# A graph and expert layer on one core: the first group's aggregation projected early, weight splits spread over its experts, half the row statistics on ScalarE

### What does this kernel compute?

```python
xn = layernorm(x)
# graph convolution over the edges (src, dst); its own loop is added once more
deg = segment_sum(1, dst) + 1
norm = rsqrt(deg)[src] * rsqrt(deg)[dst]
h = xn @ W.T
gnn = a * xn + (1 - a) * (segment_sum(h[src] * norm, dst) + b)
# linear attention, one matrix for all nodes
q, k, v = split(xn @ w_qkv + b_qkv)          # 8 heads of 32
kv = einsum("hnd,hne->hde", ln(k), ln(v)) / N
ret = einsum("hnd,hde->hne", q, kv) + xn
mix = gelu(ret @ w1 + b1) @ w2 + b2 + xn
x = x + gnn + mix
# 8 experts, all of them for every node, one weight per expert and node
z = layernorm(x)
w = softmax(z @ Wr + br)
h = relu(bn(z @ W1[e] + b1[e]))
h = relu(bn(h @ W2[e] + b2[e]))
out = x + sum_e w[e] * (h @ Wo[e] + bo[e])
```

### What does the change do?

- Statistics: the mean and the variance of the rows in quarters 2 and 3 are no longer taken by the vector engine (`bn_stats`, `bn_aggr`) but by ScalarE, a pass for the sums and one for the squares. The loop over one-hot chunks of the vector engine is written out.
- First group: its input rows and the first part of the transposed rows are loaded at turn 17 of the key-value loop. The low parts of the small weights are made in that loop. The aggregation of its four tiles is transposed, cut and projected between the steps of the mixing weights, into banks of its own, and added to `x1`; the gelu side is projected and added afterwards.
- Expert weights: those of expert 0 have buffers of their own and are split before the first group, 1 and 2 ahead of the group loop, 3 to 7 one by one in the loop over the experts of group 0, which is taken out of the hardware loop.

```diff
@@ scalar @@
-            for i in range(4):
-                act.wait_ge(S["ln_var"], 7 * i + 7)
-                act.activation(T["rstd"][...], T["mv"][...], ACT.Sqrt, ...)
-                ...
+            def row_sums(i):
+                for t in range(7 * i, 7 * i + 7):
+                    act.activation(T["sq"][:, 0:D], x_all[:, t, :], ACT.Copy, accum_out=T["sums"][:, t, 0:1])
+            def row_squares(i):
+                for t in range(7 * i, 7 * i + 7):
+                    act.activation(T["sq"][:, 0:D], x_all[:, t, :], ACT.Square, bias=T["nmean"][:, t:t + 1],
+                                   accum_out=T["sums"][:, t, 1:2])
+            for i in range(2):
+                ...
+                normalize(i)
+            for i in (2, 3):
+                row_sums(i)
+            for i in (2, 3):
+                row_squares(i)
+                ...
+            for i in (2, 3):
+                normalize(i)
...
             def group(g, prepare, ahead):
                 for e in range(1, EXP - 1):
+                    if alone(g) and e < 6:
+                        weights_high(e + 2)
                     if prepare and e in (1, 3, 5):
                         agg_low(q * TG + (e // 2 + 1))
                     expert_relu(0, g, e + 1)
@@ vector @@
             row_scales(1)
-            row_stats(2)
             one_hots(3, 1)
-            row_scales(2)
-            row_stats(3)
             one_hots(4, 0)
-            row_scales(3)
-            with dve.Fori(2, NCH // 2 - 1) as i:
-                one_hots(i * 2 + 1, 1)
-                one_hots(i * 2 + 2, 0)
-            one_hots(NCH - 1, 1)
+            for c in range(5, NCH):
+                one_hots(c, c % 2)
+                if c in (7, 9):
+                    negate_means(2 if c == 7 else 3)
+                if c in (13, 16):
+                    row_scales(2 if c == 13 else 3)
...
+            agg_cut(0, 0)
+            agg_own(0, 1, ags[:, 1, :])
             # gains and biases of the experts, then rT, rb (mixing weights)
+            add_agg(0)
+            agg_cut(0, 1)
+            agg_own(0, 2, ags[:, 2, :])
+            weights_low(0)
             # wms low, cm
+            add_agg(1)
+            agg_cut(0, 2)
+            agg_own(0, 3, ags[:, 3, :])
+            add_agg(2)
+            agg_cut(0, 3)
             mlp(0)
-            for t in range(TG):
-                if t < 2:
-                    agg_own(0, t + 1, ags[:, t + 1, :])
-                residual(0, t)
-                ...
-                for e in ((), (), (1,), (2, 3))[t]:
-                    weights_low(e)
+            add_agg(3)
+            residual(0, 0)
+            residual(0, 1)
+            scales(0, 0)
+            ...
             def group(g, prepare, ahead):
                 for e in range(1, EXP - 1):
+                    if alone(g) and e < 6:
+                        weights_low(e + 2)
@@ tensor @@
             agg(TG, 0)
+            agg_transpose(0, 0)
             # rT
+            project_agg(0)
+            agg_transpose(0, 1)
             # wm
+            project_agg(1)
+            agg_transpose(0, 2)
             ...
-            agg_transpose(0, 0)
             mlp(0)
+            project_agg(2)
+            agg_transpose(0, 3)
+            agg(TG, 1)
+            project_agg(3)
             for t in range(TG):
-                project(0, t)
-                if t == 1:
-                    agg(TG, 1)
-                if t < TG - 1:
-                    agg_transpose(0, t + 1)
+                project_mlp(t)
```

More of the change, by code:

```diff
@@ L164, in build @@
         bs = sb("bs", [P, 2, 2, D], f32)
+        x1 = sb("x1", [P, TG, D], f32)
+        ag1 = sb("ag1", [P, D], f32)
+        ag2 = sb("ag2", [P, D], f32)
+        aT = sb("aT", [128, 2, 2, P], f32r)
         t2 = sb("t2", [128, 2, GN], f32)
@@ L185, in build, with hi_of, lo_of, base_of @@
         wT = sb("wT", [96, P], f32r)
-        whi = sb("whi", [128, EXP, 3, 2, D], f32r)
+        whi0 = sb("whi0", [128, 3, 2, D], f32r)
+        wlo0 = sb("wlo0", [128, 3, 2, D], f32r)
+        whi = sb("whi", [128, EXP - 1, 3, 2, D], f32r)
         with ExitStack() as raw:
-            wraw = sb("wraw", [128, EXP, 3, 2, D], f32, raw)
-        wlo = sb("wlo", [128, EXP, 3, 2, D], f32r)
+            wraw = sb("wraw", [128, EXP - 1, 3, 2, D], f32, raw)
+        wlo = sb("wlo", [128, EXP - 1, 3, 2, D], f32r)
         t1 = sb("t1", [128, 2, GN], f32)
         h1 = sb("h1", [128, 2, 2, GN], f32r)
+        with ExitStack() as early:
+            bs0 = sb("bs0", [P, 2, 2, D], f32, early)
         h2 = sb("h2", [128, 2, 2, GN], f32r)
+        def hi_of(e):
+            return whi0[:, :, :, :] if e == 0 else whi[:, e - 1, :, :, :]
+        def lo_of(e):
+            return wlo0[:, :, :, :] if e == 0 else wlo[:, e - 1, :, :, :]
+        def base_of(q, t, i):
+            if alone(q) and t > 1:
+                return bs0[:, t - 2, i, :]
+            return bs[:, t % 2, i, :]
         B = [ctx.enter_context(nc.psum_tensor(f"bank{i}", [128, 512], f32)) for i in range(8)]
@@ L270, in mt_of @@
             return B[t % 2][:, 0:2 * P] if alone(q) else MT
-        def mp_of(q, t):
-            return B[5][:P, 0:D] if alone(q) and t % 2 else MP
+        PA = [B[4 + t % 2][:P, 0:D] for t in range(TG)]
+        PX = [B[2 + t][:P, 0:D] for t in range(TG)]
         def mt_count(q, at):
@@ L329, in _ @@
                 load_window(t)
[L330 to L335, removed]
             def load_base(t, k):
@@ L347, in load_xg, with load_first @@
                              xnT_d[ds(q * TG, TG), :, :].rearrange("t p n -> p t n")).then_inc(S["xg_in"], 16)
-            sp.sem_inc(S["out_sent"], 1)
[L351 to L358, removed]
+            def load_first():
+                sp.wait_ge(S["xc_out"], 16)
+                sp.wait_ge(S["own_out"], 64)
+                sp.wait_ge(S["bo_lo"], 1)
+                sp.wait_ge(S["fb_over"], 1)
+                for t in range(TG):
+                    for i, part in ((0, xc_d), (1, self_d)):
+                        sp.dma_start(base_of(0, t, i), part[t * P:t * P + P, :]).then_inc(S[f"bs_in{t}"], 16)
+                for k in range(XT):
+                    sp.wait_ge(S[f"xT_out{k}"], 16)
+                load_xg(0)
+            for t in range(NT):
+                sp.wait_ge(S["xT_lo"], t + 1)
+                sp.dma_start(xnT_d[t, :, :], xT[:, t % XT, :, :, :].rearrange("p h c n -> p (h c n)").bitcast(f32))\
+                    .then_inc(S[f"xT_out{t % XT}"], 16)
+                if t + 4 < NT:
+                    load_window(t + 4)
+                if t == BASE_TURN:
+                    load_first()
+            sp.sem_inc(S["out_sent"], 1)
             def group_loads(q, tiles):
@@ L364, in group_loads @@
                     load_base(q * TG + (t + 2), t % 2)
+            for t in range(2):
+                sp.wait_ge(S["bs_used"], t + 1)
+                load_base(TG + t, t)
             sp.wait_ge(S["g_ps"], 2)
+            for k in range(XT):
+                sp.wait_ge(S[f"xT_out{k}"], 16 * (NT // XT))
             load_xg(1)
-            group_loads(0, TG)
             ov = out_d.rearrange("(g t p) d -> g p t d", t=TG, p=P)
@@ L557, in agg_low, with weights_high, agg_high @@
                     .then_inc(S["alo_ready"], 1)
+            def weights_high(e):
+                act.wait_ge(S[f"w_in{e}"], 16)
+                if e == 0:
+                    act.wait_ge(S["own_out"], 64)
+                act.activation(hi_of(e), wst[:, :, :, :] if e == 0 else wraw[:, e - 1, :, :, :],
+                               ACT.Copy).then_inc(S["w_hi"], 1)
+            def agg_high(q, t):
+                if alone(q):
+                    after(act, "pa_ps", t)
+                else:
+                    after(act, "mp_ps", q * 8 + t if t else q * 8 - 4)
+                act.wait_ge(S["mt_ps"], (mt_count(q, A_AT[t]) if t else a0_count(q)) + 1)
+                act.activation(aT[:, 0, :, :], MT.rearrange("p (c n) -> p c n", c=2), ACT.Copy)\
+                    .then_inc(S["mt_hi"], 1)
             for t in range(NT + 2):
@@ L565, in _ @@
                     agg_low(EVAC_TURNS[t])
+                if t == WREST_TURN - 2:
+                    for w, o, m in ((wgT, O_WT, D), (w2s, O_W2, D), (wrs, O_WR, EXP)):
+                        act.activation(w[:, 0, :, :], wsm[:, :, o:o + m], ACT.Copy).then_inc(S["wrest_hi"], 1)
                 if 1 <= t <= NT:
                     kv_square(t - 1)
-            for w, o, m in ((wgT, O_WT, D), (w2s, O_W2, D), (wrs, O_WR, EXP)):
-                act.activation(w[:, 0, :, :], wsm[:, :, o:o + m], ACT.Copy).then_inc(S["wrest_hi"], 1)
+            weights_high(0)
+            agg_high(0, 0)
+            agg_high(0, 1)
             act.wait_ge(S["wm_ps"], 1)
@@ L648, in load_weights @@
             def load_weights(e):
-                act.dma_start(wraw[:, e, :, :, :], wffn_d[:, e, :, :, :]).then_inc(S[f"w_in{e}"], 16)
```

(196 more changed lines are left out.)

99 lines of the change are left out of this document (43 added, 56 removed).

### Where does the old version spend its time?

One profiled execution on the slowest core, in us unless ns is written; L12 is line 12 of the kernel. 1 busy time (PEld: TensorE's weight loads), 2 busy tenths in 40 slices (PEclk: granted clock), 3 DMA queues, 4 the chain that ended last, 5 costly groups with the idle time before them and its releaser, 6 DMA issues.

```text
span 848.9 us, 14009 instructions
## 1 busy us (share of the span) xinstructions
PE 759.8 (90%) x4490; PEld 694.5 (82%) x4490; DVE 527.5 (62%) x1163; ACT 426.2 (50%) x692; POOL 494.6 (58%) x492
## 2 busy tenths in 40 slices
PE   2654899966599999999999999999999999999996
PEld 1542677745489999999999999999999999988995
DVE  6988676755756565656655665656555656554453
ACT  3516233315655556545555456555555555554552
POOL 4106777772157777777677777777777777300000
PEclk9999999968689999999999999999999999999998
DMA  9907566557433335333443335333543334100000
GB/s 250 367 11 212 177 179 177 169 165 240 165 110 106 106 109 159 109 116 107 122 130 110 112 112 158 108 105 91 164 117 107 109 104 121 56 0 23 2 1 22
DMA packets 53563, 104.10 MB, mean 123 GB/s; under 512 B 13818, under 2 KB 36826, under 8 KB 53335
## 3 DMA queue, kind: packets, MB, share of 16 engines
q0 software_dynamic: 22624, 61.96, 25.4%
q1 hardware_dynamic: 29895, 36.20, 13.5%
q10 hardware_dynamic: 1008, 5.51, 1.8%
HBM read 87.55 MB, written 19.29 MB: 126 GB/s over the span
## 4 chain that ended last, share of the span: by engine, by line
PE 75%; POOL 9%; DVE 6%; issue 5%; DMA 3%; ACT 2%; SPq 0%; DVEq 0%; ACTq 0%; POOLq 0%; PEldq 0%
PE bank L1324 11%; POOL G L437 8%; PE bank L1429 7%; PE bank L1430 6%; PE bank L1431 6%; PE bank L1397 5%; PE bank L1398 5%; PE bank L1399 5%; PE bank L1411 5%; PE bank L1412 5%; PE bank L1417 5%; PE bank L1488 2%; PE bank L1490 2%; PE bank L1489 2%; PE bank L1453 1%
## 5 line engine op out<-in xcount | busy, mean ns | idle before, releaser
L437 POOL DMA_INDIRECT G<-table_d,win x448 | 472.1, 1054 | 186.3 <-issue 140.7
L599 ACT ACTIVATE t<-bank,bnbi,bnsc 128x448 f32<-128x448 f32 x224 | 156.0, 722 | 142.9 <-PE bank L1417 71.0
L1047 DVE TENSOR_TENSOR h<-t,h 128x896 fp32r<-128x896 f32 x112 | 121.9, 1093 | 169.6 <-ACT h L609 168.9
L609 ACT ACTIVATE h<-t 128x896 fp32r<-128x896 f32 x112 | 105.7, 951 | 68.1 <-PE bank L1431 67.9
L1429 PE MATMUL bank<-whi,h 128*112 128x256 f32 x448 | 129.7, 290 | 3.8 <-DVE acc L1149 3.8
L1430 PE MATMUL bank<-wlo,h 128*112 128x256 f32 x448 | 128.5, 287 | 0.0
L1431 PE MATMUL bank<-whi,h 128*112 128x256 f32 x448 | 128.3, 286 | 0.0
L1324 PE MATMUL bank<-G,oh 128*112 128x512 f16 x448 | 114.8, 400 | 4.5 <-DMA G<-table_d,win 4.3
L1324 PEld LDWEIGHTS bank<-G,oh 128*112 128x112 f16 x448 | 100.6, 283 | 7.3 <-DMA G<-table_d,win 5.2
L1397 PE MATMUL bank<-x2T,whi 128*128 128x448 f32 x224 | 89.3, 398 | 0.9 <-DVE x2T L1081 0.9
L1149 DVE SCALAR_TENSOR_TENSOR acc<-bank,wn,acc 112x256 f32<-112x256 f32 x196 | 81.6, 475 | 8.9 <-PE bank L1431 8.9
(11 more groups left out here) (228 smaller groups left out, 1301.5 us busy)
## 6 DMA issues: line engine op xcount, KB each, us to landing
G<-table_d,win POOLq DMA_INDIRECT x448
xnT_d<-xT SPq DMA_DIRECT2D x28, 224.0 KB, 2.6
xg<-xnT_d SPq DMA_DIRECT2D x7, 896.0 KB, 5.4
wraw<-wffn_in ACTq DMA_DIRECT2D x7, 768.0 KB, 6.2
x_all<-x_in SPq DMA_DIRECT2D x4, 784.0 KB, 12.1
self_d<-xn SPq DMA_DIRECT2D x4, 784.0 KB, 12.0
xc_d<-x_in SPq DMA_DIRECT2D x1, 3136.0 KB, 19.7
bs<-xc_d SPq DMA_DIRECT2D x28, 112.0 KB, 2.2
```

The source lines that it names most:

```text
L437: pool.indirect_dma_start(G[:, u, s, :], None, table_d, bass.IndirectOffsetOnAxis(ap=win[:, t, u * US + s, 0:1], axis=0),).then_inc(S[f"ga ...
L599: act.activation(buf[:, c, :], banks[c][:, 0:GN], ACT.Relu, bias=bnbi[:, l, e, c:c + 1], scale=bnsc[:, l, e, c:c + 1]).then_inc(S[name + " ...
L1047: dve.tensor_tensor(hi[:, 1, :, :], buf[:, :, :], hi[:, 0, :, :].bitcast(f32), ALU.subtract)\
```

### How long did it take before?

| | before |
|---|---|
| median of 3 runs | 849.54 us |
| profiled execution | 850.6 us, span 848.9 us |
| TensorE (PE) | 759.8 us busy, 90% |
| VectorE (DVE) | 527.5 us, 62% |
| ScalarE (ACT) | 426.2 us, 50% |
| GpSimd (POOL) | 494.6 us, 58% |
| chain that ended last | PE 75%, POOL 9%, DVE 6%, issue 5%, DMA 3%, ACT 2% |

### Faster or slower?

The edit saved 2.3% of the run time.

The changed kernel takes 828.39 us (median of 4 runs, 827.22 to 832.16) against 849.4 us before (median of 4): a ratio of 0.9766, 95% interval 0.9741 to 0.9791, so 2.3% faster, which is 20 us by the ratio and 21 us between the medians. Its profiled execution took 829.42 us, with a span of 827.7 us.

The account below looks back on a forecast made before the run. Limits: the vector engine up to the table build, one group's serial preparation, then a full TensorE. Sum: 849.5 - 5 (start) - 11 (preparation) + 3 (splits in the first full group) = 836.5 us, range 828 to 845.

Parts of the forecast that it names:

- What sets the time: After the first group's preparation: TensorE is full, 20.00 us busy in a 20 us stretch, so an earlier start shortens the kernel.
- The preparation: First group's aggregation to the first full group: 57.8 us shrinks to an estimated 46.5, a gain of 11 us.
- The mixing weights: In the first group's preparation: they come perhaps 1 us later, as the vector engine serves the aggregation between their steps.
- The splits: Expert weight splits in the first group's preparation: 1.15 + 1.76 us on the chain leave it.
- What the first full group pays: Six expert splits inside or just ahead of that group: 0.5 us of TensorE wait each, 3 us given back.
- The start: Up to the count: 5.9 us of statistics leave the vector engine, 1 us charged for ScalarE, gathers about 5 us earlier.
- The forecast slower case: Six splits each stop TensorE 2.9 us, clock falls, key-value product loses 5 us: near 856 us; chance of slower 0.04.

### Why was the prediction right in its direction and too small in its size?

The main cause is the early projection of the aggregation side in the first group, with the order of its norms that goes with it. With these alone put back, the changed kernel took 847.97 us (ratio to before 0.9958); with them kept, and the splits, the statistics and the loads all back in their places, it took 835.17 us (0.9823), against 828.39 us (0.9766) for the whole change.

- **What sets the time.** The prediction said that from the first full group on TensorE is full, so that bringing this group forward shortens the kernel. That held: the group starts 25.3 us earlier (234.50 to 209.21 us), and the kernel is 21.2 us shorter in span; 5.2 us are given back in that group, and the rest of the kernel differs by 1.1 us.

- **The preparation.** This is the stretch from the first group's aggregation to the first full group. It was estimated to shrink from 57.8 to 46.5 us, 11 us in all: 12 from the projections and splits, less 1 for mixing weights that come later. It shrank to 36.3 us, by 21.5. This is the term that was mis-sized most. The estimate took the splits (1.15 + 1.76 us on the chain) off and shortened the projections, but it did not add up the waits around each tile. Before, TensorE waited in this stretch 8.8 us for a tile's own aggregation, 1.6 us for its cut and 6.1 us for the norm's cut behind the splits; after, none of these stand in its list of waits. From the gelu's matmuls to the first layer the time fell from 31.9 to 16.1 us, and from there to the first full group from 11.6 to 7.8 us, as the next group's first aggregation is now added ahead of the first expert's cut and the softmax. One of the waits before also held a load of rows into a buffer that another tile had freed (2.1 us on the chain); with the projection put back and these loads early, the stretch from the gelu's matmuls to the first layer still took 29.4 us.

- **The mixing weights.** From the aggregation to the gelu's matmuls the changed kernel took 1.9 us less (12.4 in place of 14.3), where 1 us more was expected. Two things differ there: before, TensorE waited 2.6 us for the first tile's aggregation and its transposes stood ahead of the gelu's matmuls, and the granted clock was 0.62, against 1.00 after (the aggregation's eight matmuls took 1.89 in place of 3.77 us). The charge itself was about right: with the projection put back this stretch took 11.55 us, 0.9 us less than in the changed kernel.

- **The splits.** The prediction took them as a part of the chain that is freed. Alone they are worth nothing: the kernel before with only the splits moved took 850.88 us (ratio 1.0016, 0.999 to 1.0042), its preparation 0.8 us shorter and its first full group 2.9 us longer. The 2.3 us that it gained ahead of the first layer were mostly lost again behind it, where TensorE's granted clock was 0.50 (0.65 before). In the rebuilt order the splits count: with them put back ahead of the first full group, the preparation is 7.3 us longer, that group 6.2 us shorter, and the kernel takes 835.28 us. The chain then goes through three splits on ScalarE (1.37 or 1.38 us each) and one on the vector engine (1.76 us); in the kernel before it went through one on each (1.15 us, a piece of an instruction that takes ScalarE 1.47 us in all, and 1.76 us).

- **What the first full group pays.** 3 us of waits were charged, 0.5 us for each of six splits. The five traces with splits inside this group all show 2.8 or 2.9 us of waits, and the three with the splits ahead of it none of these, so the sum was right. How it was made up was not: the waits are two, 1.8 us for the vector engine behind a split and 1.0 or 1.1 us for gathered rows. The group became 5.2 us longer (93.0 to 98.2 us) because TensorE was also busy 2.3 us longer for the same matmuls, at a granted clock of 0.94 in place of 0.96. In the changed kernel with late loads, with the old statistics and with the old projection the group took 95.2, 94.9 and 95.1 us, at a granted clock of 0.97.

- **The start.** 5 us were expected from taking 5.9 us of statistics off the vector engine. The prediction saw ScalarE's idle space, but gave its 28 passes and what follows them only 1 us of cost. They cost 0.42 us (sums) or 0.51 us (squares) each plus 0.19 us to read the accumulator, and filled ScalarE from 23.77 to 40.5 us. The vector engine did finish its one-hot chunks 4.4 us earlier, but the count was copied out at 51.80 in place of 53.45 us, as ScalarE had the last quarter's rows and two conversions to do ahead of it. It began that quarter 1.54 us late, behind the vector engine, which had stood 2.54 us waiting for constants from GpSimd; so both engines are on the way to the count. From the first row statistics to the copy of the count, the four traces with the new statistics took 41.2 to 41.6 us and the two with the old ones and the same written-out loop 42.3 us: 0.6 to 1.1 us came of the change. At the preparation nothing of it can be shown: it starts between 172.9 and 179.4 us in the traces with the new statistics, and between 174.3 and 176.7 us in those with the old. The 3.8 us by which it starts earlier in the changed kernel's trace lie within that spread. With the statistics back on the vector engine the kernel took 831.09 us (0.9794, 0.9752 to 0.9835), which these runs cannot tell from the whole change.

For ScalarE's pass the Trainium skill (ScalarE: Activation LUTs, What ACT_TABLE_LOAD costs) states 280 ns + 0.833 ns an element with a pointer as bias and 186 ns + 0.833 ns with scale and bias in the instruction; for 256 elements these would be an estimated 493 and 399 ns. The trace agrees within 4%, at 507 and 415 ns. The accumulator read is an instruction of its own there, of 186 ns.

The range of 828 to 845 us held the 828.39 us, at its edge, and in part by luck: an expected start that was 4 us too large took back part of a preparation that was 10 us too small. The forecast slower case, in which each split holds TensorE up for 2.9 us and the clock falls, came only in small: TensorE was busy for 95.30 of the 98.17 us of that group, at a granted clock of 0.94.

### What carries over to other kernels?

In a stretch where one unit of work goes through all engines in turn, count the waits of the engine that is full afterwards, tile by tile, and ask for each which of its inputs were there long before; here the aggregation's rows were ready before the gelu's side, and projecting them in the shadow of the mixing weights, with the norms one after another behind, was worth 14.8 us of the preparation (51.1 us with this put back, 36.3 with it). Work that is moved out of such a stretch gains as far as the engine that does it sets the pace there: the same weight splits were worth 0.8 us of the preparation in the old order and 7.3 us in the new. And work that is taken off a full engine must be priced on the one that takes it, instruction by instruction, together with what stands behind it in that engine's order: of 5.9 us of statistics taken off the vector engine, 0.6 to 1.1 us were gained at the count.

The Trainium skill (Perfetto Trace Analysis, Optimization Strategy) advises to find the gaps of the engine, to ask what blocks it, and to make that start sooner, and to interleave regimes with different limits. This case's trace agrees: the aggregation side, moved into the gaps that TensorE had between the steps of the mixing weights, is the 14.8 us above.

### What did the runs show of the hardware that was not expected?

Loads that are issued early to be out of the way may meet others. With the early projection put back and the loads of the first group's rows left at their early turn, these eight loads and one larger load went out at 134.66 to 138.77 us, and until 146.77 us TensorE waited for rows that GpSimd had gathered (waits from 125 to 172 us: us in total, times, longest; then DMA issues of the sync engine: start us, us):

```profile
PE bank L1408 <- DMA G<-table_d,win: 3.5, 1, 3.5
```

```profile
134.66 0.35 SPq L367 DMA_DIRECT2D bs<-xc_d  x1
135.07 0.67 SPq L367 DMA_DIRECT2D bs<-self_d  x1
...
138.77 0.41 SPq L356 DMA_DIRECT2D xg<-xnT_d  x1
```

The changed kernel with the splits put back has the same wait, of 2.3 us, until 144.03 us. The changed kernel's own trace and the one with the old statistics, with the same loads at the same turn, have none there, and neither have the four traces with the loads late. So such a wait stands in two of the four traces with early loads; that the loads caused it was not tried by itself.
